# Routing logits with the bias summed in PSUM, and the last gate and up weights split one chunk earlier

**Profile.** One profiled execution on the slowest core, in us unless ns is written; L12 is line 12 of the kernel. 1 busy time (PEld: TensorE's weight loads), 2 busy tenths in 40 slices (PEclk: granted clock), 3 DMA queues, 4 the chain that ended last, 5 costly groups with the idle time before them and its releaser, 6 DMA issues.

```text
span 154.6 us, 2735 instructions; the slowest of 8 cores (151.7 to 154.6 us)
## 1 busy us (share of the span) xinstructions
PE 141.0 (91%) x850; PEld 91.9 (59%) x850; DVE 105.6 (68%) x299; ACT 89.2 (58%) x189; POOL 87.8 (57%) x144
## 2 busy tenths in 40 slices
PE   6668998999999999999798999999999998888981
PEld 2126764776776676855555756666555544667870
DVE  3148958689749567689994799989795314349861
ACT  3016397633842954495696547586866997124740
POOL 8153679859898367862955659874506330001760
PEclk9999999999999999999999999999999999999999
DMA  4899970000000026171020403000000000000000
GB/s 66 203 271 318 344 196 4 0 0 0 2 0 0 0 46 164 25 179 46 24 57 15 102 0 88 18 0 2 0 4 0 2 0 4 0 0 0 4 0 34
DMA packets 5661, 8.57 MB, mean 55 GB/s; under 512 B 816, under 2 KB 3312, under 8 KB 5520
## 3 DMA queue, kind: packets, MB, share of 16 engines
q1 hardware_dynamic: 5504, 8.33, 20.2%
q10 hardware_dynamic: 144, 0.08, 0.4%
HBM read 5.92 MB, written 0.13 MB: 39 GB/s over the span
## 4 chain that ended last, share of the span: by engine, by line
PE 60%; DVE 5%; ACT 4%; POOL 3%; issue 2%; POOLq 1%; DVEq 0%; ACTq 0%
PE psum L1385 10%; PE psum L1323 10%; PE psum L1139 9%; PE psum L1365 8%; PE psum L1201 6%; PE psum L1220 3%; PE psum L1361 2%; PE psum L1183 2%; PE psum L1397 2%; DVE hidden L947 1%; PE psum L1277 1%; PE psum L1335 1%; POOL rstd L507 1%; PE psum L1252 1%; POOL q_heads L535 1%
## 5 line engine op out<-in xcount | busy, mean ns | idle before, releaser
L766 ACT ACTIVATE probs<-psum 128x512 f32<-128x512 f32 x64 | 35.4, 603 | 14.6 <-PE psum L1365 8.2
L441 POOL TENSOR_TENSOR hidden_low<-hidden,hidden_high 128x512 fp32r<-128x512 f32 (+3 forms) x25 | 28.8, 1156 | 16.0 <-ACT hidden_high L712 15.5
L1323 PE MATMUL psum<-k_rows,q_heads 128*128 128x512 f32 x64 | 25.3, 415 | 0.1
L1000 DVE CUSTOM_DVE_ANT_0 silu<-psum,decay 128x512 f32<-128x512 f32 x32 | 20.3, 687 | 3.5 <-PE psum L1323 3.5
L535 POOL CAST q_heads<-q_turned 32x256 fp32r<-32x256 f32 x36 | 14.2, 395 | 14.8 <-ACT q_turned L759 12.4
L993 DVE TENSOR_REDUCE top<-psum 128x1 f32<-128x512 f32 x32 | 20.3, 682 | 3.2 <-PE psum L1323 3.1
L712 ACT ACTIVATE hidden_high<-hidden 128x512 fp32r<-128x512 f32 (+3 forms) x27 | 14.9, 556 | 11.8 <-DVE hidden L947 11.8
L1139 PE MATMUL psum<-xT_high,w_gate_up_high 128*128 128x512 f32 (+1 forms) x51 | 19.7, 385 | 0.6 <-DVE w_gate_up_low L421 0.4
L947 DVE TENSOR_TENSOR hidden<-gated,psum 128x512 f32<-128x512 f32 (+1 forms) x24 | 14.2, 597 | 8.3 <-PE psum L1183 6.6
L1365 PE MATMUL psum<-q_heads,k_rows 128*128 128x512 f32 x48 | 19.2, 439 | 0.0
L1139 PE MATMUL psum<-xT_low,w_gate_up_high 128*128 128x512 f32 (+1 forms) x51 | 18.2, 358 | 0.0
(11 more groups left out here) (136 smaller groups left out, 256.7 us busy)
## 6 DMA issues: line engine op xcount, KB each, us to landing
decay_exp<-in_decay_exp_dram SPq DMA_DIRECT2D x1, 1024.0 KB, 13.3
decay<-in_decay_dram SPq DMA_DIRECT2D x4, 256.0 KB, 7.0
raw_rows<-keys_high SPq DMA_DIRECT2D x8, 128.0 KB, 2.6
x<-in_x_dram SPq DMA_DIRECT2D x2, 256.0 KB, 7.3
probs<-in_down_dram SPq DMA_DIRECT2D x1, 512.0 KB, 8.5
probs<-in_gate_up_dram SPq DMA_DIRECT2D x1, 512.0 KB, 8.5
q_all<-in_q_all_dram SPq DMA_DIRECT2D x1, 512.0 KB, 9.8
raw_rows<-keys_low SPq DMA_DIRECT2D x4, 128.0 KB, 2.7
```

The source lines that it names most:

```text
L441: eng.tensor_tensor(hid_parts[1][n % RING][rows, 0:F.width], hid[n % HID][rows, 0:F.width], hid_parts[0][n % RING][rows, 0:F.width].bitcas ...
L766: act.activation(probs[:, w % SLOTS, 2 * pair:2 * pair + 2], score_of(u).rearrange("p (j t) -> p j t", j=2), ACT.Exp).then_inc(exp_s, 1)
L1000: dve.tensor_tensor_reduce(junk[:, b % 2], tile_of(b), table, 1.0, -3.0e38, ALU.add, ALU.max, top[:, b:b + 1]).then_inc(tile_free_s, 1)
L1323: pe.matmul(tile_of(b), q_heads[:, g, j, i * P:(i + 1) * P], k_rows[:, g, at:at + SLAB], start=True, stop=True).then_inc(tile_s, 1)
```

**Old kernel.**

| | before |
|---|---|
| time, median of 3 runs (lowest to highest) | 157.78 us (156.65 to 166.79) |
| profiled execution: its time, its span on the slowest core | 156.65 us, 154.6 us |
| spans of the eight cores | 151.7 to 154.6 us |
| TensorE busy | 141.0 us (91%) |
| VectorE, ScalarE, GpSimd busy | 105.6, 89.2, 87.8 us |
| granted clock of TensorE, by core | 0.991 to 1.000 |

**Task.**

```python
def moe(x):                                   # x: layer-normed tokens
    r = sigmoid(x @ gate_w + gate_b)          # 16 experts
    values, indices = top_k(r, k=2)
    values = values / sum(values, axis=-1, keepdims=True)
    hg, hu = einsum('bsd,edi->bsei', x, wg), einsum('bsd,edi->bsei', x, wu)
    out = einsum('bsei,eid->bsed', silu(hg) * hu, wd)
    return x + shared_mlp(x) + sum(values * take(out, indices))
x = x + 0.5 * moe(layernorm(x))
x = x + attention(layernorm(x))               # 16 heads of 8 channels, position bias
x = x + 0.5 * moe(layernorm(x))
```

**Modification.** The routing weights and the bias (laid out in the same columns as before) are both split into high and low parts. A 128x128 matrix of 1/128, `average`, multiplied by the bias parts, which are the same in every partition, starts the sum of the logits in PSUM; the products with xT_high come next, and those with xT_low last. ScalarE reads the logits from PSUM and writes tanh(z/2) into `sig`. VectorE searches the two largest in these values instead of in the sigmoid; since sigmoid(z) is (1 + tanh(z/2)) / 2, the sum of the two is taken with 2 added, and the replaced value is -1, so that the difference is 1 + tanh. The constant that fills unused places becomes -3. The last piece of the gate and up weights (`C_`) is rounded by ScalarE before `weights_out(ffn1, 0)` and subtracted by VectorE after chunk 1 instead of chunk 2; the moments of the second slab follow the first hidden chunk. Some products that keep TensorE busy are taken out.

```diff
-LINKS = 5
+LINKS = 3
...
-        w_gate = sb("w_route_parts", 2 * E, F32R)
+        route_in = early[:, P:P + 2 * E]
+        route_parts = sb("w_route_parts", 4 * E, F32R).rearrange("p (k n e) -> p k n e", k=2, n=2)
+        average = sb("average", P, F32R)
...
-                pool.memset(two, -1.0).then_inc(fill_s, 1)
-                pool.memset(sig, -1.0).then_inc(fill_s, 1)
+                pool.memset(two, -3.0).then_inc(fill_s, 1)
+                pool.memset(sig, -3.0).then_inc(fill_s, 1)
+                pool.memset(average.bitcast(F32), 1.0 / P).then_inc(fill_s, 1)
...
                 def tanh(F, s):
-                    act.wait_ge(F.z_s, s + 1)
-                    act.activation(wts[:, F.tiles[s]], wts[:, F.tiles[s]], ACT.Tanh, scale=0.5).then_inc(F.tanh_s, 1)
+                    act.wait_ge(F.logits_s, s + 1)
+                    act.activation(sig[:, F.tiles[s], 0:E], logits_of(F, s), ACT.Tanh, scale=0.5).then_inc(F.tanh_s, 1)
...
                 silu_of(ffn1, 2)
+                weights_high(C_)
                 weights_out(ffn1, 0)
...
-                    if n == 1:
-                        weights_high(C_)
...
-                def logits(F, s):
-                    w, ps_ = wts[:, F.tiles[s]], logits_of(F, s)
-                    dve.wait_ge(F.logits_s, s + 1)
-                    dve.tensor_tensor(w, ps_[:, :, 1], gate_b.unsqueeze(1).to_broadcast([P, F.tps, E]),
-                                      ALU.add).then_inc(F.link_s, 1)
-                    dve.wait_ge(F.link_s, LINKS * s + 1)
-                    dve.tensor_tensor(w, w, ps_[:, :, 0], ALU.add).then_inc(F.z_s, 1)
...
                     dve.wait_ge(F.tanh_s, s + 1)
-                    dve.tensor_scalar(sig[:, t, 0:E], wts[:, t], 0.5, 0.5, ALU.mult, ALU.add).then_inc(F.link_s, 1)
-                    dve.wait_ge(F.link_s, LINKS * s + 2)
                     for n in range(t.start, t.stop):
                         ins = dve.max(top8[:, n], sig[:, n, 0:E])
                     ins.then_inc(F.link_s, 1)
+                    dve.wait_ge(F.link_s, LINKS * s + 1)
+                    dve.tensor_copy(two[:, t, 0:2], top8[:, t, 0:2])
+                    dve.scalar_tensor_tensor(sums[:, t], top8[:, t, 0], 2.0, top8[:, t, 1],
+                                             ALU.add, ALU.add).then_inc(F.link_s, 1)
+                    dve.wait_ge(F.link_s, LINKS * s + 2)
+                    for n in range(t.start, t.stop):
+                        dve.match_replace(rep[:, n], two[:, n], sig[:, n], -1.0)
+                    dve.reciprocal(inv[:, t], sums[:, t]).then_inc(F.link_s, 1)
...
-                logits(ffn1, 0)
                 route(ffn1, 0)
+                hidden_of(ffn1, 0)
                 moments(norm1[1])
-                hidden_of(ffn1, 0)
                 for n in range(1, NS * N):
                     chunk(ffn1, n)
+                    if n == 1:
+                        weights_low(dve, C_)
                     if n == 2:
-                        weights_low(dve, C_)
                         turned_low(norm1[1])
-                    if n == 4:
-                        logits(ffn1, 1)
...
-                def logits(F, s):
-                    pe.wait_ge(xt_low_s, F.norms[s].nth_low + 1)
+                def bias(F, s):
+
                     to = logits_of(F, s)
                     for k in range(F.tps):
+                        for part in range(2):
+                            pe.matmul(to[:, k], average, route_parts[:, part, 1], start=(k == 0 and part == 0), stop=False,
+                                      skip_group_check=True)
+
+                def logits(F, s):
+                    to = logits_of(F, s)
+                    pe.wait_ge(xt_s, F.norms[s].nth + 1)
+                    for k in range(F.tps):
                         cols = slice((s * F.tps + k) * P, (s * F.tps + k + 1) * P)
-                        pe.matmul(to[:, k].rearrange("p w e -> p (w e)"), xT[0][:, cols], w_gate, start=True,
-                                  stop=False, skip_group_check=True)
-                        ins = pe.matmul(to[:, k, 0], xT[1][:, cols], w_gate[:, 0:E], start=False, stop=True,
+                        for part in range(2):
+                            pe.matmul(to[:, k], xT[0][:, cols], route_parts[:, part, 0], start=False, stop=False,
+                                      skip_group_check=True)
+                    pe.wait_ge(xt_low_s, F.norms[s].nth_low + 1)
+                    for k in range(F.tps):
+                        cols = slice((s * F.tps + k) * P, (s * F.tps + k + 1) * P)
+                        ins = pe.matmul(to[:, k], xT[1][:, cols], route_parts[:, 0, 0], start=False, stop=True,
                                         skip_group_check=True)
                     ins.then_inc(F.logits_s, 1)
...
                     if n == 3:
+                        bias(ffn1, 1)
                         logits(ffn1, 1)
...
-                start_clock(5)
+                start_clock(2)
+                pe.wait_ge(fill_s, 4)
                 pe.wait_ge(gate_low_s, 1)
+                bias(ffn1, 0)
                 logits(ffn1, 0)
...
                 gate_up(ffn1, 2)
-                keep_warm(6)
                 turn_weights(ffn1, 0)
...
                 turn(norm3)
-                keep_clock(out_ps, 4)
+                bias(ffn2, 0)
+                keep_clock(out_ps, 2)
                 logits(ffn2, 0)
```

More of the change, by code:

```diff
@@ L223, in build_program @@
         early, late = sb("early", sum(EARLY.values())), sb("late", sum(LATE.values()))
-        ident, gate_w, gate_b = columns(early, EARLY)
+        ident = early[:, 0:P]
         w_q, w_k, w_v, w_proj, b_q, b_k, b_v, b_proj = columns(late, LATE)
@@ L315, in logits_of @@
         def logits_of(F, s):
-            return (wt_ps, aux_ps)[s][:, 0:F.tps * 2 * E].rearrange("p (n k e) -> p n k e", n=F.tps, k=2)
+            return (wt_ps, aux_ps)[s][:, 0:F.tps * E].rearrange("p (n e) -> p n e", n=F.tps)
         x_in_s = [sem(f"x_in_{s}") for s in range(NS)]
@@ L351, in __init__ @@
                 self.cols = [slice(s * width, (s + 1) * width) for s in range(ns)]
-                (self.logits_s, self.z_s, self.tanh_s, self.link_s, self.chosen_s, self.split_s, self.parts_s,
+                (self.logits_s, self.tanh_s, self.link_s, self.chosen_s, self.split_s, self.parts_s,
                  self.wt_ps_s, self.wt_s, self.gate_s, self.silu_s, self.up_s, self.gated_s, self.w_s, self.hid_s,
@@ L355, in __init__ @@
                     sem(f"{name}_{k}") for k in (
-                        "logits", "z", "tanh", "link", "chosen", "split", "parts", "wt_psum", "wt", "gate", "silu",
+                        "logits", "tanh", "link", "chosen", "split", "parts", "wt_psum", "wt", "gate", "silu",
                         "up", "gated", "weights", "hidden", "hidden_high", "hidden_low", "down", "sum", "turned",
@@ L594, in _ @@
                 pool.wait_ge(gate_high_s, 1)
-                pool.tensor_tensor(w_gate[:, E:2 * E], gate_w, w_gate[:, 0:E].bitcast(F32),
-                                   ALU.subtract).then_inc(gate_low_s, 1)
+                pool.tensor_tensor(route_parts[:, 1], route_in.rearrange("p (n e) -> p n e", n=2),
+                                   route_parts[:, 0].bitcast(F32), ALU.subtract).then_inc(gate_low_s, 1)
                 pool.wait_ge(xn_s, TPS)
@@ L783, in _ @@
                 act.wait_ge(early_s, 16)
-                act.activation(w_gate[:, 0:E], gate_w, ACT.Copy).then_inc(gate_high_s, 1)
+                act.activation(route_parts[:, 0], route_in.rearrange("p (n e) -> p n e", n=2), ACT.Copy).then_inc(gate_high_s, 1)
                 turned(norm1[0])
@@ L787, in _ @@
                 weights_high(B_)
+                act.wait_ge(fill_s, 3)
                 tanh(ffn1, 0)
@@ L911, in route @@
                     ins.then_inc(F.link_s, 1)
-                    dve.wait_ge(F.link_s, LINKS * s + 3)
[L913 to L919, removed]
+                    dve.wait_ge(F.link_s, LINKS * s + 1)
[6 more added lines that the diff above has]
+                    dve.reciprocal(inv[:, t], sums[:, t]).then_inc(F.link_s, 1)
+                    dve.wait_ge(F.link_s, LINKS * s + 3)
                     dve.tensor_tensor(wts[:, t], sig[:, t, 0:E], rep[:, t, 0:E], ALU.subtract).then_inc(F.chosen_s, 1)
@@ L1093, in _ @@
                 turned_low(norm3)
-                logits(ffn2, 0)
                 route(ffn2, 0)
@@ L1178, in weights @@
                     if e == 0:
-                        pe.wait_ge(F.z_s, 1)
+                        pe.wait_ge(F.tanh_s, 1)
                     back = 1 if F is ffn1 else 2
```

**Estimate beforehand.** TensorE was taken to set the pace in both feed-forward stages. First-stage gains of 1.7 us less 1.3 us gave 0.4, plus 0.3 in the last stage: 0.7 us of 157.78; predicted 156.9 us, range 155.4 to 158.3.

**Effect.** The edit cost 2.7% of the run time.

The changed kernel took 160.87 us (median of 12 runs, 159.89 to 170.92) against 157.23 us of the kernel before (13 runs), and is slower: the ratio is 1.0267, with a 95% interval of 1.0221 to 1.0313, about 4.2 us.

The account below looks back on a forecast made before the run.

Parts of the forecast that it names:

- The earlier split: First stage: last gate and up split made one chunk sooner, ending near 22 instead of 25.49 us; 0.8 us gained.
- The second slab's 12 added products: First stage, second slab's logits: 20 products where 8 were, none hidden, 0.11 us each; 1.3 us back on TensorE.
- The rival put against the forecast: First stage: early split stalls TensorE on the second chunk for 1.76 us, nothing won, 12 products on top; about 158.7 us.
- The six warming products as mere filling: First stage: six warming products (1.56 us) fill TensorE while the routing chain runs; it still waits 0.37 us for weight parts.
- a routing chain 0.9 us shorter: First stage: tanh about 0.9 us sooner than 14.36, turn of the weights from 18.71 to about 17.8; 0.9 us gained.
- The last block's 0.3 us: Last stage: a gated product and the half sum out of the way sooner, turn and wait for wT shifting; 0.3 us gained.
- Two of four products moved ahead of xT_low: Last stage: two of four products run before xT_low; 0.22 us gained.
- The run of 27 products: Last stage: TensorE's run lasts until 141.50 although routing finishes about 0.9 us sooner, so the turn only shifts with it.

**Why the prediction was wrong.**

**The main cause.** The change puts a wait of 1.6 us and longer runs of 16-column products into TensorE's work in the first block, and TensorE's granted clock falls there from 1.00 to 0.50 (2.4 to 1.2 GHz) for some microseconds on most cores: on 59 of 64 cores over eight executions, where the kernel before had 0 of 128 over sixteen. On the slowest core the mean grant from 24 to 36 us was 0.72, 3.4 us of full clock lost, while that core became 4.0 us longer. Taken apart on the chip: with VectorE's earlier subtraction put back the kernel took 158.99 us instead of 160.87; with the second slab's logits also cut from 20 products to 8 it took 156.45, level with the kernel before (156.58); with the first slab's cut too, 155.44. (The two kernels with cut logits leave out the bias and the low part of the routing weights, so they price the products and are no version of the block.) That is 1.9 us for the earlier subtraction, 2.5 for the second slab's 12 added products and 1.0 for the first slab's, against a gain of about 1.1 us of all that is left of the change. Counted from the kernel before of each group of runs it is 2.1, 2.0 and 1.2 us.

**The earlier split was to end near 22 us and bring 0.8 us: it brought a loss of about 2 us.** By size this is the step that failed most, 2.7 us or more from forecast to measurement; alone on the kernel before, the same edit cost 2.8 us (159.68 against 156.87). The 0.8 us were large to begin with: the row read for them has 0.41 us of idle time of TensorE. The prediction then took the 1.76 us of the subtraction from its old place. In the new place it took 3.40 us, and chunk 2's gated product, and with it TensorE, waited 1.64 us. The cause of the length is shown: with GpSimd's split of the down weights started only after it, the same subtraction took 1.22 us. In the changed kernel it ended 1.09 us after GpSimd's split did. The Trainium skill, "SBUF — State Buffer", section "SBUF: two separate sides", says that VectorE and GpSimd share one pair of ports as an exclusive lock, which a VectorE operation with two inputs in SBUF needs when GpSimd reads SBUF, and that the later of the two fully blocks. The trace agrees with it: behind the end of GpSimd's split, the 1.09 us left are about the 1.22 us of the subtraction by itself. The 1.76 us of before, beside GpSimd's split of hidden values, may have held some 0.5 us of the same, which no run tested by itself. The wait matters through the clock: in the kernel before with the earlier subtraction alone, cores that waited 1.57 us and kept their clock were 152.9 us long, and one that waited as long and lost it 157.1.

**The second slab's 12 added products at 0.11 us each, 1.3 us in all: the count and the own time were right, the price was not.** Added alone to the kernel before, 12 such products delayed TensorE by 1.45 us, and on three of eight cores the clock then fell to 0.50 though TensorE was not idle from the first of them to the fall. The time rose by 1.7% (interval 0.4% to 3.0%), about 2.6 us, which by itself doesn't separate the two parts. In the changed kernel with the subtraction put back, taking them away brought 2.0 to 2.5 us and every fall of the clock between 18 and 40 us was gone. The prediction took the clock of 1.00 in the rows as given, and did not ask what the busy time behind it consisted of.

**The rival put against the forecast, that the stall eats the whole gain and the products come on top, 158.7 us: right in kind, too small.** Both losses came; the clock's was missing. A core whose clock held paid 1.1 us in all, close to the 0.9 us of this rival.

**The six warming products as mere filling, and a routing chain 0.9 us shorter: right in size, with a risk unseen.** The turn of the weights did start 0.9 us sooner, or 1.1 us counted from the core's first gate product. Putting the warming products back (with all else changed) gave 159.51 to 163.14 us, nowhere near the kernel before, so their loss is not the main cause. The first slab's 12 added products stood in the sum at nothing, as hidden behind the making of xT_low. Their time was hidden (the first gate product came 1.65 us after the start of xT_low, and 1.73 before), yet taking them away brought 1.0 us. In that slab the clock fell between 11 and 18 us on 20 of 32 profiled cores with 20 short products and 2 of start_clock ahead, on 2 of 8 with 20 and 5, on 3 of 8 with 8 and 2 (8 of 80 over all ten executions of that kernel), and on none of 24 with 8 and 5. The bias products, meant to stand outside the chain, also pushed the products with xT_high back: on core 0 these started 0.44 us after xT_high was there (9.97 against 9.53), and tanh 1.89 us after the start of xT_low, not 2.45 as before, so that 0.56 of the 0.9 us at this point came.

**The last block's 0.3 us: 0.17 us,** from the start of xT_low to the end. Two of four products moved ahead of xT_low were to give 0.22 us of it; the first gate product came 0.07 us sooner behind xT_low. The run of 27 products ends the wait for the routing, as was said.

**The range** (155.4 to 158.3) was made of terms at full clock only, so it lacked the one term that set the result, and slower by over 2% had a chance of 5%. The sum of the terms, 0.7 us off 157.78, gives 157.1; the forecast of 156.9 is 0.2 us lower, and nothing says why.

**What to carry to other kernels.**

Where a profile's TensorE is at full clock with work from wall to wall, a run of 16-column products is no small item even at 0.11 us each: after some 20 of them in a row, or after a wait of 1.6 us, the granted clock fell here on some of the cores, to half, and stayed low for 3 to 14 us. Price such an edit at its time and at a fall, look at the granted clock core by core, and remember that the time is that of the slowest of eight cores, so that a fall which hits some cores in some places is mostly paid. An operation of VectorE moved beside one of GpSimd is to be priced by its new neighbour; and to move the neighbour away only helps if that one's results are not waited for as well: with GpSimd's split held back the kernel still took 160.52 us.

**What the hardware showed that was not expected.**

The clock fell with TensorE busy throughout by its records: the 12 products added to the kernel before stand back to back, and on one core the change to 0.50 comes within the eight that follow them, on two others 1.2 and 1.3 us behind those. The Trainium skill, "TensorE: Matmul & The Clock Gate", section "What's actually happening", says that the lower clock is the default and that activity lifts it. The traces agree in that the clock came back under work: in the kernel before with the earlier subtraction, core 0 was at 0.50 from 22.5 us, TensorE was busy throughout, and the grant was 1.00 again at 32.8 us. The fall was not the same on all cores: in eight executions of the changed kernel it came on six, seven or all of the eight cores, and in one of them a core kept 1.00 throughout at 153.3 us while another lost 3.4 us to the clock and reached 158.6.

VectorE's subtraction of 128x1024 took 3.40 us beside GpSimd's split of the down weights, and 1.22 us with that split held back and nothing else changed; at its old place, beside GpSimd's split of hidden values, it took 1.76 us.
